# The queries of a two-layer attention kernel spread over the heads in four GpSimd instructions, and VectorE's two chains taken link by link in turns

## The chip, the cores and the metric

One Trainium2 chip. The kernel runs on 8 of its cores at once, each with 4 of the 32 batches and a copy of the weights. The time is that of the slowest core, in device microseconds. Five engines are spoken of: TensorE (PE in the profile, its weight loads PEld), VectorE (DVE), ScalarE (ACT), GpSimd (POOL) and SyncE (SP), which here only issues transfers (DMA).

## What is computed

Per batch: 100 tokens of width 128, a context of 1444 rows of width 96. Two layers, each of cross attention with 16 heads of 8 columns and a feed-forward part, each added with a tanh gate.

```
x = x + tanh(g0) * xattn0(layernorm(x), ctx)     # softmax over 1444 keys, 16 heads
x = x + tanh(g1) * ffn0(layernorm(x))            # 16 experts gate q, k, v and o of one causal head of 64
x = x + tanh(g2) * xattn1(layernorm(x), ctx)
x = x + tanh(g3) * ffn1(x)                       # layernorm, 2 of 8 experts by a router, and a shared one
```

## The kernel before, in words

There are eight **passes** of attention on a core (2 layers x 4 batches), and `pipeline` runs them in eleven **steps** from -2 to 8. In each step four passes are under way at once: the one in main (scores, exp, values), the one that is coming (maxima of its scores, its values V), the one being prepared (keys K, queries X and Q, first products N) and the one that has ended (output projection). Steps 1 to 4 also normalise and gate the tokens of a batch for the first mixture (`gated_batch`), steps 2 to 5 compute it, steps 5 to 8 normalise and route for the second mixture (`routed_batch`), which is a block of its own at the end (`mixture_of_experts`, from 472 us on).

A step has 48 positions (`UNITS`, s = 0 to 47). At each position each engine does its part of one unit of scores, then what the table `USERS` puts there. All of it goes through four PSUM slots in turn: TensorE fills one when it has been read, ScalarE or VectorE empties it. The order on each engine is fixed in the program; engines wait for each other by semaphores only. The positions that matter here: M products to 33, FX at 19, FL at 26, X at 28, Q at 30, T at 38, N products from 39.

**Maxima.** For each of 13 tiles of 128 rows of spread-out queries (Qm: 16 heads x 100 queries, zero outside the own head) TensorE makes three products with the rounded keys (L957): M for the coming pass, N, the first four tiles, for the one being prepared. VectorE reduces them (L717, L721), and after the last one (M 38, position 33) writes mmax (L725). TensorE transposes that (T, L961); VectorE splits it (`shifts`, L735 to L739), SyncE writes it out (L474, mscr) and reads it back into Qp (L476), which the scores of the next step wait for.

**Queries.** The norm (`normalise_queries`) begins at position 16, X transposes it (L964), Q projects it (L967), L748 adds the bias and scales (q32). Then GpSimd spreads it: `spread_queries` (L519), one instruction of 128 x 1600 elements, which multiplies q32 by the mask of heads into Qm and raises `qm_ok` by one. Meanwhile VectorE splits q32 into three bf16 parts (`query_parts`, L753 to L756), which SyncE writes out (L467). GpSimd's other work: splitting the keys (`split_keys`, L506 to L511), before the spread in steps 0 to 5 and behind it in steps -2 and -1, and scaling the experts' inputs by the gate (L529, `scale_experts`, four instructions, behind the spread in steps 1 to 4).

**SyncE's queue** in each step: `pack` of the coming pass (12 transfers of Qp, 6 of Kp), `shift_rows`, `write_queries`, `write_keys` (L461, waits for the split of the keys). In the trace the transfers of one queue come in this order.

**Chains.** Work of VectorE in which each instruction needs the one before is a generator. `linked` issues an instruction, yields, and on the next call waits for its semaphore. `under_way` is one list of such chains; `advance(PACE)`, called at the end of every position with PACE = 2, takes two links of the first chain in it, and goes over to the next chain when one ends. `finish` runs the list until a named chain is over. The chains: the tokens' norm (10 links and fxn, L270; begun at 12), its norms for the gate (9, at 12), the queries' norm (10 and xq, at 16), the gate (L275 to L282 and L791; 9 links, at 26), its weights (L797 to L800, at 29), the parts of the queries (L753 to L756, at 30). In a gating step they run in this order, the norm of the queries from position 21, the parts from 32. The layer norms share their scratch tiles (`ln_work`).

Of the kernel before, what the change touches and what calls it, by code (L numbers as in the profile page):

```python
# [21 lines left out]
B = BATCHES // CORES  # L22
NQ, D = 100, 128
NK, DC = 1444, 96
H = 16
HD = D // H
TOK = B * NQ
P = 128
# [45 lines left out]
def _parts(sizes):  # L74
# [28 lines left out]
    (30, "Q", 0), (36, "RL", 0), (T_AT, "T", 0), (40, "FT", 0), (43, "FT", 1), (43, "FT", 2), (45, "FT", 3))  # L103
XS_PARTS = 4

PACE = 2
# [104 lines left out]
def rounded(ap):  # L211
    return ap.bitcast(F32R)
# [90 lines left out]
def pipeline(nc, env, ap, moe_w):  # L303
# [13 lines left out]
    with st:  # L317
# [11 lines left out]
        root_bits = sb("root_bits", [NQ, 1], mybir.dt.int32)  # L329
        ln_work = (stat, mv, var, rstd, root_bits, root_t)  # L330
        xq, xqT, q32, qr = sb("xq", [NQ, D]), sb("xqT", [D, NQ]), sb("q32", [D, NQ]), sb("qr", [D, NQ])
        qs = sb("qs", [D, 3, NQ], BF16)
# [15 lines left out]

        rxn = sb("rxn", [NQ, D])
        rnm, rex, rsum = sb("rnm", [NQ, 1]), env["rex"], env["rsum"]  # L350
# [42 lines left out]
        ones, ssq, desc_i = xsT[:, 0:P], env["ssq"], env["desc_i"]  # L393
        sim_r, sim_t, sim_bits = sb("sim_r", [D, FE]), sb("sim_t", [D, FE]), sb("sim_bits", [D, FE], mybir.dt.int32)
        W_LOADS = 16 * 3
# [40 lines left out]
        with nc.Block() as block:  # L436
# [63 lines left out]
            def _(pool):  # L500
# [13 lines left out]
                def spread_queries(step, j):  # L514

                    wait_read(pool, step, "Q")
                    if j >= 2:
                        pool.wait_ge(m_ready, j - 1)
                    nc.gpsimd.tensor_tensor(rounded(Qm[:, j % 2, 0:MROWS].rearrange("p (h c) -> p h c", h=H)),  # L519
                                            bm(q32[:], H), bc(heads_of, NQ), ALU.mult).then_inc(qm_ok, 1)  # L520

# [137 lines left out]
            def _(dve):  # L659
# [17 lines left out]

                under_way = []

                def begin(name, stage):  # L680
                    under_way.append((name, stage))

                def advance(steps):
                    for _ in range(steps):
                        while under_way and next(under_way[0][1], True):
                            under_way.pop(0)

                def finish(name):
                    while any(name == n for n, _ in under_way):
                        advance(1)  # L690

# [49 lines left out]
                def queries(step):  # L741

                    j = prep(step)
                    wait_full(dve, step, "Q")
                    if j >= 1:
                        dve.wait_ge(qm_ok, j)
                        dve.wait_ge(q_out, 16 * j)
                    now_read(nc.vector.tensor_scalar(q32[:], slot_of(step, "Q")[:, 0:NQ], bq_sb[:, j // B:j // B + 1],  # L748
                                                     HD ** -0.5, ALU.add, ALU.mult), step, "Q")
# [70 lines left out]
                def normalise_routed(b):  # L820

                    last = yield from layer_norm(nc, linked, x_sb[:, cols(b, D)], rxn[:], ln_work, again=True)
                    last.then_inc(rx_ok, 1)

                def normalise_queries(step):
                    j = prep(step)
                    if j >= 1:
                        wait_read(dve, step - 1, "X")
                    last = yield from layer_norm(nc, linked, x_sb[:, cols(j % B, D)], xq[:], ln_work)
                    last.then_inc(qx_ok, 1)  # L830
# [7 lines left out]
                def normalise_directions():  # L838

                    yield from inverse_root(nc, linked, sim_r[:], ssq[:], sim_bits[:], sim_t[:])  # L840
                    yield from linked(nc.vector.tensor_tensor(sim_n, sim_n, sim_r[:], ALU.mult))
                    dve.wait_ge(gates_ok, 2)
                    yield from linked(nc.vector.tensor_scalar_add(gs, gs, 1.0))
                    yield from linked(nc.vector.reciprocal(gs, gs))
# [92 lines left out]
            def _(pe):  # L937
                def fill(step, kind, i):
# [14 lines left out]
                    elif kind in "MN":  # L953
                        part = THIRD_OF[i % NTH]
                        pe.wait_ge(qm_ok, j + 1)
                        pe.wait_ge(k_round, NTH * j + part + 1)
# [56 lines left out]
                    elif kind == "FO":  # L1013
                        for n in range(EP):
                            if n % 4 == 0:
                                wait_read(pe, step, "FM", n // 4)
                            last = nc.tensor.matmul(slot[0:NQ, 0:D], mixT[:, cols(n, NQ)], woe_sb[:, n, :],
                                                    start=(n == 0), stop=(n == EP - 1))
                    elif kind == "RX":
                        pe.wait_ge(rx_ok, j + 1)  # L1020
                        last = nc.tensor.transpose(slot[:, 0:NQ], rxn[:], ident[0:NQ, 0:NQ])
                    elif kind == "RL":
                        wait_read(pe, step, "RX")
                        last = nc.tensor.matmul(slot[0:NQ, 0:E], xg[:, cols(j, NQ)], rt, start=True, stop=True)
# [383 lines left out]
```

## Time and profile before

| | |
|---|---|
| median of 3 runs | 547.47 us (545.54 to 548.53) |
| profiled execution | 544.8 us; span of its slowest core (7) 543.0 us |
| spans of the eight cores | 532.8 to 543.0 us, granted clock 0.918 to 0.940 |
| TensorE, matmuls | 442.6 us busy (82%), 5222 |
| VectorE | 347.8 us busy (64%), 980 instructions |
| ScalarE | 302.8 us busy (56%) |
| GpSimd | 151.3 us busy (28%), 127 instructions |
| transfers | 41.6 MB, mean 77 GB/s |

Times are those of core 7, from the start of its span. A row of the timeline merges neighbours of the same line; its last bracket is the idle time of the engine just before and what ended it ("issue": nothing that the profile shows). PEclk is the granted clock of TensorE as a share of full speed, 1.00 for 2.4 GHz and 0.50 for 1.2 GHz.

The kernel's stages on the core: loads and first preparation to 65 us, six steps (0 to 5) from there to about 384 with some 50 to 60 us each, the last ones to 472, the second mixture to the end.

### The profile page before, as it was taken

How to read it: one execution, taken by the hardware profiler on the slowest of the kernel's cores; microseconds unless marked ns; L12 is line 12 of the kernel's file. 1: busy time of each engine (PE TensorE's matmuls, PEld its weight loads, DVE VectorE, ACT ScalarE, POOL GpSimd, SP SyncE). 2: the span in 40 equal slices, each digit the busy share in tenths (PEclk: the TensorE clock that was granted, in tenths of full speed). 3: DMA queues.
4: the chain of work that ended last, by engine and by line, in shares of the span. 5: the costliest groups of instructions: out<-in, count | busy, mean ns of one | idle time of the engine just before them, and what ended most of it. 6: DMA issues, size and time to landing. Idle time of an engine off the chain costs nothing. (4 is left out here: it accounts for less than half of the span.)

```text
span 543.0 us, 13871 instructions; the slowest of 8 cores (532.8 to 543.0 us)
## 1 busy us (share of the span) xinstructions
PE 442.6 (82%) x5222; PEld 327.1 (60%) x5222; DVE 347.8 (64%) x980; ACT 302.8 (56%) x692; POOL 151.3 (28%) x127
## 2 busy tenths in 40 slices
PE   1594389798889887988799979979995788499996
PEld 0362257565667666856576757666673556368774
DVE  3898276568873878385946795567872322587663
ACT  0352285485764676455566665647883859255331
POOL 1727260225231604070504340342000022045410
PEclk9996597797989998998899999989997969699999
DMA  8839749139425902490039403850376780000000
GB/s 168 235 93 115 111 76 117 16 102 117 52 92 70 106 3 81 67 117 7 2 101 118 51 2 97 108 63 2 98 93 80 226 258 2 0 2 1 1 0 17
DMA packets 25129, 41.63 MB, mean 77 GB/s; under 512 B 11807, under 2 KB 12863, under 8 KB 24935
## 3 DMA queue, kind: packets, MB, share of 16 engines
q1 hardware_dynamic: 25063, 40.73, 43.8%
q8 instruction: 43, 0.70, 0.6%
q14 instruction: 23, 0.19, 0.2%
HBM read 30.82 MB, written 9.77 MB: 75 GB/s over the span
## 5 line engine op out<-in xcount | busy, mean ns | idle before, releaser
L631 ACT ACTIVATE probs<-scores 128x400 f32<-128x400 f32 (+1 forms) x384 | 177.8, 507 | 106.7 <-PE scores L1037 105.6
L957 PE MATMUL slot<-k_r,Qm 128*128 128x480 f32 (+1 forms) x312 | 142.6, 494 | 10.7 <-DVE k_r L701 4.7
L1037 PE MATMUL scores<-Qp,Kp 99*128 99x200 bf16 (+1 forms) x768 | 127.2, 266 | 13.8 <-DMA Qp<-mscr 8.6
L717 DVE TENSOR_REDUCE mx<-slot 128x1 f32<-128x484 f32 x104 | 68.4, 658 | 77.6 <-PE slot L957 77.2
L1051 PE MATMUL o_ps<-probs,V 128*9 128x100 f32 (+1 forms) x3072 | 93.1, 264 | 16.1 <-issue 16.1
L1037 PEld LDWEIGHTS scores<-Qp,Kp 99*128 99x128 bf16 (+1 forms) x768 | 62.4, 107 | 61.4 <-issue 32.3
L1051 PEld LDWEIGHTS o_ps<-probs,V 128*9 128x9 f32 (+1 forms) x3072 | 66.7, 95 | 36.4 <-issue 25.0
L957 PEld LDWEIGHTS slot<-k_r,Qm 128*128 128x128 f32 x312 | 62.6, 208 | 23.5 <-DVE mx L721 9.7
L611 ACT ACTIVATE over<-slot 128x480 f32<-128x480 f32 x104 | 60.1, 578 | 21.5 <-PE slot L957 21.4
L721 DVE CUSTOM_DVE_ANT_0 over<-slot,over 128x480 f32<-128x480 f32 x104 | 67.7, 651 | 5.6 <-PE slot L957 5.4
L506 POOL TENSOR_TENSOR key_space<-key_space 128x480 f32<-128x480 f32 (+1 forms) x24 | 26.6, 1109 | 127.0 <-DVE key_space L705 127.0
L519 POOL TENSOR_TENSOR Qm<-q,columns 128x1600 fp32r<-128x1600 f32 x8 | 23.0, 2872 | 120.6 <-DVE q L748 120.6
L946 PE MATMUL slot<-ctx,wkv 96*128 96x480 f32 (+1 forms) x48 | 25.8, 625 | 10.9 <-PEq L396 10.9
L951 PE MATMUL slot<-wkv,ctx 96*128 96x128 f32 (+1 forms) x192 | 32.2, 294 | 2.2 <-DVE mx L717 2.2
L951 PEld LDWEIGHTS slot<-wkv,ctx 96*128 96x128 f32 (+1 forms) x192 | 29.7, 202 | 5.0 <-DVE mx L717 3.1
L1201 ACT ACTIVATE silu<-clip 128x400 f32<-128x400 f32 x33 | 17.7, 536 | 24.9 <-DVE clip L1248 24.8
L573 ACT ACTIVATE V<-slot 128x256 f32<-128x256 f32 (+1 forms) x48 | 18.9, 394 | 20.6 <-PE slot L951 20.5
L511 POOL TENSOR_TENSOR key_space<-key_space 128x480 bf16<-128x480 f32 (+1 forms) x24 | 28.7, 1196 | 1.9
L508 POOL TENSOR_TENSOR key_space<-key_space 128x480 bf16<-128x480 f32 (+1 forms) x24 | 27.1, 1131 | 0.0
L1166 PE MATMUL y_ps<-hT,key_space 128*128 128x400 f32 x64 | 27.0, 508 | 0.0
L1261 DVE TENSOR_TENSOR hT<-silu,up_ps 128x400 f32<-128x400 f32 x29 | 16.5, 568 | 9.5 <-PE up_ps L1082 9.4
L566 ACT ACTIVATE key_space<-slot,columns 128x480 f32<-128x480 f32 (+1 forms) x24 | 15.8, 661 | 10.2 <-PE slot L946 10.0
(227 smaller groups left out, 609.9 us busy)
## 6 DMA issues: line engine op xcount, KB each, us to landing
Kp<-kscr SPq DMA_DIRECT2D x48, 361.0 KB
kscr<-key_space SPq DMA_DIRECT2D x8, 1083.0 KB, 5.6
expert_space<-in_f_wgu SPq DMA_DIRECT2D x1, 4096.0 KB, 17.4
ctx<-in_ctxT SPq DMA_DIRECT2D x4, 541.5 KB, 15.7
expert_space<-in_f_w SPq DMA_DIRECT2D x1, 2048.0 KB, 20.5
Qp<-qscr SPq DMA_DIRECT2D x96, 12.5 KB
qscr<-qs SPq DMA_DIRECT2D x8, 75.0 KB, 2.7
rows<-in_rows SPq DMA_DIRECT2D x1, 266.0 KB, 8.8
```

Source lines behind the costliest of these rows:

```text
L506: nc.gpsimd.tensor_tensor(kr[:, third], k32[:, third], ks[:, 0, third], ALU.subtract).then_inc(k_res, 1)
L508: nc.gpsimd.tensor_tensor(ks[:, 1, third], k32[:, third], ks[:, 0, third], ALU.subtract).then_inc(k_res, 1)
L511: nc.gpsimd.tensor_tensor(ks[:, 2, third], kr[:, third], ks[:, 1, third], ALU.subtract).then_inc(k_split, 1)
L611: done = nc.scalar.activation(over[:, (MT * j + tile) % 2, :], src[:, 0:NPAIR], ACT.Relu)
L631: nc.scalar.activation(probs[0:w, n % NP_], scores[0:w, n % NE, 0:QW], ACT.Exp).then_inc(exped, 1)
L717: now_read(nc.vector.tensor_reduce(mx[:, 0, i:i + 1], src[:, 0:CUT[1]], AX.X, ALU.max), step, kind, n)
L721: now_read(nc.vector.tensor_tensor_reduce(more, src[:, 0:NPAIR], more, 1.0, -3.0e38, ALU.add, ALU.max, mx[:, 1, i:i + 1]), step, kind, n)
L951: last = nc.tensor.matmul(slot[0:KW[t], c:c + D], ctx_sb[:, j % B, KS[t]:KS[t] + KW[t]], wv_sb[:, j // B, :], start=True, stop=True)
L957: last = nc.tensor.matmul(slot[:, 0:CUT[part + 1] - CUT[part]], rounded(Qm[:, j % 2, cols(i // NTH, P)]), rounded(k_r[:, j % 2, CUT[part]: ...
L1037: last = nc.tensor.matmul(scores[0:KW[n], unit % NE, cols(a, 2 * NQ)], Kp[0:ROWS + SH, nb, g, KS[n]:KS[n] + KW[n]], Qp[0:ROWS + SH, nb, co ...
L1051: last = nc.tensor.matmul(o_ps[32 * a:32 * a + HD + 1, cols(q, NQ)], V[0:KW[n], j % 2, n, 4 * q + a, :], probs[0:KW[n], unit % NP_, cols(a ...
L1166: nc.tensor.matmul(y_ps[:, 0:TOK], sdn if e == E else wdn[:, e, c, :], hT[:, k % NB, :], start=(k == 0), stop=(k == NC - 1)).then_inc(down ...
```

## The change

1. `spread_queries` makes four instructions of 400 elements (4 heads each) in place of one of 1600, each raising `qm_ok` by one. Who waited for n spreads now waits for 4n (`queries`), and TensorE's M and N products wait for the quarters that hold the tile's rows.
2. `under_way` becomes two lists: "queries" (the norm of the queries and their parts) and "tokens" (everything else). Of the two links of a position the first is taken from the queries' list and the second from the tokens'; where one list is empty both come from the other. A call that finds its chain ended goes on to the next chain of the same list, as before; where that list has none left, nothing is issued for it. `finish` runs its own list only.
3. The norm of the queries gets its own scratch (`lnq_work`); the scratch of the experts' directions (`sim_r`, `sim_t`, `sim_bits`) is laid over `rxn`.

The order of links in a gating step by this: position 16 takes the first of the queries' norm and the ninth of the tokens'; fxn comes at 18 instead of 17; the norms for the gate end at 26, before FL is used; at 30 stand L753 and L282, at 31 L754 and L791, at 32 L755 and L797, at 33 (behind mmax) L756 and L798.

```diff
+QM_PARTS = 4
+        lnq_work = (sb("q_stat", [NQ, 6]), sb("q_mv", [NQ, 2]), sb("q_var", [NQ, 1]), sb("q_rstd", [NQ, 1]),
+                    sb("q_bits", [NQ, 1], mybir.dt.int32), sb("q_root", [NQ, 1]))
...
-        rxn = sb("rxn", [NQ, D])
+        rxn_space = sb("rxn", [P, D])
+        rxn = rxn_space[0:NQ, :]
...
-                    nc.gpsimd.tensor_tensor(rounded(Qm[:, j % 2, 0:MROWS].rearrange("p (h c) -> p h c", h=H)),
-                                            bm(q32[:], H), bc(heads_of, NQ), ALU.mult).then_inc(qm_ok, 1)
+                    for n in range(QM_PARTS):
+                        some = cols(n, H // QM_PARTS)
+                        dst = rounded(Qm[:, j % 2, cols(n, MROWS // QM_PARTS)].rearrange("p (h c) -> p h c", h=H // QM_PARTS))
+                        nc.gpsimd.tensor_tensor(dst, bm(q32[:], H // QM_PARTS), bc(heads_of[:, some], NQ), ALU.mult)\
+                          .then_inc(qm_ok, 1)
...
-                under_way = []
+                under_way = {"queries": [], "tokens": []}
+                LIST_OF = {"queries": "queries", "parts": "queries"}
 
                 def begin(name, stage):
-                    under_way.append((name, stage))
+                    under_way[LIST_OF.get(name, "tokens")].append((name, stage))
+
+                def advance_one(stages):
+                    while stages and next(stages[0][1], True):
+                        stages.pop(0)
 
                 def advance(steps):
-                    for _ in range(steps):
-                        while under_way and next(under_way[0][1], True):
-                            under_way.pop(0)
+
+                    for n in range(steps):
+                        first, second = under_way["queries"], under_way["tokens"]
+                        if n % 2:
+                            first, second = second, first
+                        advance_one(first if first else second)
...
-                        dve.wait_ge(qm_ok, j)
+                        dve.wait_ge(qm_ok, QM_PARTS * j)
...
-                        pe.wait_ge(qm_ok, j + 1)
+                        pe.wait_ge(qm_ok, QM_PARTS * j + -(-min((i // NTH + 1) * P, MROWS) // (MROWS // QM_PARTS)))
```

## Rows read from the trace of the kernel before

**Rows 1.** The page, part 5: one group of GpSimd instructions, with its columns
```profile
L519 POOL TENSOR_TENSOR Qm<-q,columns 128x1600 fp32r<-128x1600 f32 x8 | 23.0, 2872 | 120.6 <-DVE q L748 120.6
```

**Rows 2.** Waits of TensorE from 65 to 470 us: total us, times, longest
```profile
PE slot L961 <- DVE mmax L725: 12.8, 5, 2.8
```

**Rows 3.** Instructions of one line: duration in ns, least/median/most, first and last start
```profile
L529 POOL TENSOR_TENSOR expert_space<-fxn,rw x16: 1033/1046/1058, 149.8 to 325.2; 100x512 f32<-100x512 f32 x16
...
L791 DVE SCALAR_TENSOR_TENSOR mask<-chosen,idle,mask x4: 2794/2795/2798, 145.6 to 318.0; 100x16 f32<-100x16 f32 x4
```

**Rows 4.** Timeline of step 1: start, duration, engine, line, tiles, count, idle before
```profile
145.49 2.86 POOL L519 TENSOR_TENSOR Qm<-q,columns 128x1600 fp32r<-128x1600 f32 x1 [14.90 <-DVE q L748]
...
149.74 0.65 DVE L721 CUSTOM_DVE_ANT_0 over<-slot,over 128x480 f32<-128x480 f32 x1
149.78 4.07 POOL L529 TENSOR_TENSOR expert_space<-fxn,rw 100x512 f32<-100x512 f32 x4 [1.43 <-DVE rw L800]
...
150.43 0.18 DVE L725 TENSOR_REDUCE mmax<-mx 128x13 f32<-128x26 f32 x1
150.53 0.42 DVE L754 TENSOR_TENSOR qr<-q,qs 128x100 f32<-128x100 f32 x1
...
150.76 0.37 PE L961 MATMUL slot<-ident,mmax 128*13 128x128 f32 x1 [2.82 <-DVE mmax L725]
...
150.98 0.93 DVE L755 CAST qs<-qr 128x100 bf16<-128x100 f32 x1
...
152.24 1.52 PE L1051 MATMUL o_ps<-probs,V 128*9 128x100 f32 x32
```

**Rows 5.** Timeline of step 4, from the transpose of the maxima on
```profile
323.13 0.27 PE L961 MATMUL slot<-ident,mmax 128*13 128x128 f32 x1 [2.84 <-DVE mmax L725]
...
323.96 0.87 PE L1051 MATMUL o_ps<-probs,V 128*9 128x100 f32 x32
...
326.55 0.64 DVE L717 TENSOR_REDUCE mx<-slot 128x1 f32<-128x484 f32 x1
...
327.24 1.06 PE L957 MATMUL slot<-k_r,Qm 128*128 128x484 f32 x2 [0.20 <-DVE mx L717]
```

**Rows 6.** Busy time by stretch: length, engines in order, PEclk, DMA, GB/s
```profile
152.00:156.00 4.00, 4.00 (x50) 3.03 (x49) 3.62 (x9) 2.23 (x6) 1.86 (x2) 0.74 0.01 3
324.00:328.00 4.00, 3.19 (x47) 2.11 (x47) 3.86 (x10) 2.52 (x7) 2.23 (x3) 1.00 0.05 7
```

**Rows 7.** Timeline of step 5
```profile
375.29 2.89 POOL L519 TENSOR_TENSOR Qm<-q,columns 128x1600 fp32r<-128x1600 f32 x1 [15.97 <-DVE q L748]
...
379.89 0.18 DVE L725 TENSOR_REDUCE mmax<-mx 128x13 f32<-128x26 f32 x1
...
380.22 0.27 PE L961 MATMUL slot<-ident,mmax 128*13 128x128 f32 x1 [1.44 <-DVE mmax L725]
```

**Rows 8.** Timeline of step 0, TensorE
```profile
100.05 1.19 PE L1051 MATMUL o_ps<-probs,V 128*9 128x100 f32 x24 [3.57 <-issue]
```

**Rows 9.** Timeline of step 4, layer norm of the tokens and its transpose
```profile
300.75 0.18 DVE L264 BATCH_NORM_AGGREGATE mv<-stat 100x2 f32<-100x6 f32 x1
...
301.45 0.15 DVE L268 TENSOR_SCALAR var<-mv 100x1 f32<-100x1 f32 x1
...
305.90 0.35 DVE L270 TENSOR_SCALAR fxn<-x_sb,mv,rstd 100x128 f32<-100x128 f32 x1
...
306.36 0.14 PEld L980 LDWEIGHTS slot<-ident,fxn 100*128 100x128 f32 x1 [0.31 <-DVE mx L721]
```

**Rows 10.** Timeline of the start, steps -2 and -1
```profile
30.35 0.38 SPq L461 DMA_DIRECT2D kscr<-key_space  x1
...
52.88 0.35 SPq L474 DMA_DIRECT2D mscr<-mT  x1
...
62.51 0.25 SPq L476 DMA_DIRECT2D Qp<-mscr  x1
...
65.42 0.49 PE L1037 MATMUL scores<-Qp,Kp 99*128 99x200 bf16 x2 [8.59 <-DMA Qp<-mscr]
```

More of the change, by code:

```diff
@@ L393, in pipeline @@
         ones, ssq, desc_i = xsT[:, 0:P], env["ssq"], env["desc_i"]
-        sim_r, sim_t, sim_bits = sb("sim_r", [D, FE]), sb("sim_t", [D, FE]), sb("sim_bits", [D, FE], mybir.dt.int32)
+        sim_r, sim_t = rxn_space[:, cols(0, FE)], rxn_space[:, cols(1, FE)]
+        sim_bits = rxn_space[:, cols(2, FE)].bitcast(mybir.dt.int32)
         W_LOADS = 16 * 3
@@ L674, in linked @@
                     dve.wait_ge(chain, mine)
-                under_way = []
+                under_way = {"queries": [], "tokens": []}
+                LIST_OF = {"queries": "queries", "parts": "queries"}
                 def begin(name, stage):
-                    under_way.append((name, stage))
+                    under_way[LIST_OF.get(name, "tokens")].append((name, stage))
+                def advance_one(stages):
+                    while stages and next(stages[0][1], True):
+                        stages.pop(0)
                 def advance(steps):
-                    for _ in range(steps):
-                        while under_way and next(under_way[0][1], True):
-                            under_way.pop(0)
+                    for n in range(steps):
[3 more added lines that the diff above has]
+                        advance_one(first if first else second)
                 def finish(name):
-                    while any(name == n for n, _ in under_way):
-                        advance(1)
+                    stages = under_way[LIST_OF.get(name, "tokens")]
+                    while any(name == n for n, _ in stages):
+                        advance_one(stages)
                 NEEDED = {"X": "queries", "FX": "tokens", "RX": "tokens", "FL": "norms", "FA": "pairs"}
@@ L820, in normalise_routed @@
                 def normalise_routed(b):
-                    last = yield from layer_norm(nc, linked, x_sb[:, cols(b, D)], rxn[:], ln_work, again=True)
+                    last = yield from layer_norm(nc, linked, x_sb[:, cols(b, D)], rxn, ln_work, again=True)
                     last.then_inc(rx_ok, 1)
@@ L828, in normalise_queries @@
                         wait_read(dve, step - 1, "X")
-                    last = yield from layer_norm(nc, linked, x_sb[:, cols(j % B, D)], xq[:], ln_work)
+                    last = yield from layer_norm(nc, linked, x_sb[:, cols(j % B, D)], xq[:], lnq_work)
                     last.then_inc(qx_ok, 1)
@@ L838, in normalise_directions @@
                 def normalise_directions():
-                    yield from inverse_root(nc, linked, sim_r[:], ssq[:], sim_bits[:], sim_t[:])
-                    yield from linked(nc.vector.tensor_tensor(sim_n, sim_n, sim_r[:], ALU.mult))
+                    yield from inverse_root(nc, linked, sim_r, ssq[:], sim_bits, sim_t)
+                    yield from linked(nc.vector.tensor_tensor(sim_n, sim_n, sim_r, ALU.mult))
                     dve.wait_ge(gates_ok, 2)
@@ L1020, in fill @@
                         pe.wait_ge(rx_ok, j + 1)
-                        last = nc.tensor.transpose(slot[:, 0:NQ], rxn[:], ident[0:NQ, 0:NQ])
+                        last = nc.tensor.transpose(slot[:, 0:NQ], rxn, ident[0:NQ, 0:NQ])
                     elif kind == "RL":
```

## The prediction

> **What bounds the kernel now.** I read the page first. Its part 5 shows the spread of the queries (L519) eight times, 2.87 us each [rows 1]: one GpSimd instruction per pass of attention. The chain that ended last lies in the second mixture only, after 472 us, and says nothing of the stages that the change touches. So I read the waits of TensorE between 65 and 470 us: the transpose of the maxima (T, L961) waited for VectorE's mmax five times, 12.8 us in all [rows 2]. The timeline says why. In step 1 the spread runs from 145.49 to 148.35, and inside it one VectorE instruction on 100x16 elements (L791) lasts 2.79 us, as it does in all four steps that gate [rows 3, 4]; it ends at 148.38, with the spread. The same thing is seen with the scaling of the experts, four GpSimd instructions of 1.05 us (L529): L754 begins at 150.53 and ends at 150.95, just behind the first of them (149.78 + 1.05 = 150.83), and L755, from 150.98, ends at 151.91, behind the second [rows 3, 4]. So a VectorE instruction of this kind waits until the running GpSimd instruction ends and then goes ahead of the next one. Reductions out of PSUM (L717, 0.64 us) don't wait, but stand behind the one that does. What follows: mmax is late, TensorE stands 2.82 us before T in step 1 [rows 4], 2.84 in step 4 [rows 5], 1.44 in step 5 [rows 7], and in step 1 its clock is then granted at 0.74 over four microseconds (partly 1.2 GHz), while in step 4 the same idle time left it at 1.00 (2.4 GHz) [rows 6].
>
> **1. Four instructions instead of one.** The price of a quarter isn't in the trace. Lower bound: 2.86 / 4 = 0.72 us, no fixed part. Upper bound: 1.05 us, the 512 elements of L529 [rows 3]. Between them I take the line through both sizes: (2.86 - 1.05) / (1600 - 512) = 1.67 ns an element, so 400 elements take 1.05 - 0.19 = 0.86 us. Four of L529 took 4.07 instead of 4 x 1.05 [rows 4], so they overlap by 0.04: quarters end 0.86, 1.68, 2.50 and 3.32 us after the start. The spread gets longer by 0.46 us. Its users N wait until step position 39, behind T, and are not held.
>
> **2. The gating steps (1 to 4).** It matters how many VectorE instructions that contend lie between the query (Q, position 30) and mmax (33). Before: L791 alone meets the spread. After, the turns put these there, in order: L753, L282, reduction L717, L754, L791, L755, L797, then L721 and mmax. L282 ends behind quarter 1 (+0.96), L717 runs meanwhile, L754 ends behind quarter 2 or, because L717 holds it to +1.5, at about +1.8, L791 behind quarter 3 (+2.6), L755 behind quarter 4 (+3.4), L797 at +3.6; L721 starts at +3.5 and mmax 0.69 later (149.74 to 150.43 [rows 4]), at +4.2. Before it was at 150.43 - 145.49 = +4.94. Gain 0.74 us a step: much less than the 2.8 that the row of L791 suggests, because now four instructions queue where one did. Steps 1 to 3: 3 x 0.74 = 2.2. In step 4 something else came last: the shifts behind T stood behind L754 to L756, which the expert scaling held, so that reduction L717 began at 326.55 and TensorE took its slot at 327.24 [rows 5]. After the change those three are out of the way before; the scaling starts about 1 us later (L800 at +5.2, start 323.15), holds L738 and L739 to 325.3, and L717 starts there. Gain 1.25. In steps 1 to 3 this doesn't add: TensorE at the low clock was busy throughout [rows 6].
>
> **3. Steps 0 and 5.** Step 5 has no gate. L754, L755 and L756 meet quarters 1, 3 and 4, L721 starts at +3.4, mmax at +4.06, where it was +4.60 (379.89 - 375.29): gain 0.54, all of it inside the 1.44 of idle time [rows 7]. In step 0 the spread is as harmful to VectorE, but TensorE stood anyway for 3.57 us in the middle of a block of o_ps matmuls, with no releaser, until 100.05 [rows 8]. Gain 0.
>
> **4. The turns.** From position 16 on, the norm of the queries takes every second link, and that of the tokens ends one position later. The transpose FX (position 19) waits for fxn and had an idle time of 0.31 us before it [rows 9], so it has no slack. New ahead of fxn stand a link like L264 (0.18) and one like L268 (0.15): 0.33 us [rows 9], in four steps: loss 1.3. What turns save (a link needn't wait for its own predecessor: mmax to L754 start to start is 0.10 for an instruction of 0.18, L754 to L755 0.03 behind its end [rows 4]) is 0.1 us a pair; between 17 and 30 VectorE mostly waits for TensorE, so I take nothing; the end on the other side is some 10 pairs x 4 steps x 0.1 = 4 us of gain. The moved links themselves (same number, other places) cost nothing beside. Two sets of norm scratch and the tiles laid over rxn: nothing, they are in use at different times.
>
> **5. The start.** GpSimd spreads the first queries and then splits the keys without a pause; the split's end releases the write of the keys at 30.35, behind which on SyncE's queue stand twelve Qp and six Kp transfers. m_split is ready at 52.88, but its write, queued behind the Kp transfers, has landed only at 62.51; then comes the read, and scores start at 65.42 [rows 10]. So of the two results of a split spread, VectorE's earlier release of the first products disappears in 9.6 us of slack, and GpSimd's 0.46 is paid: loss 0.5. Bounds: 0 and 1.2 (4 x 1.05 - 0.12 - 2.86). The second spread (44.4 us) lies in the same slack, both ways. This queue's later passes have no such wait for DMA in the chain of TensorE.
>
> **6. The clock.** Steps 1 to 3 lose time after the idle stretch at the low clock: in step 1 from 150.76 to 152 and (1 - 0.74) / 0.5 of the next four, 3.3 us. A block of 32 o_ps matmuls takes 1.52 us then and 0.87 in step 4 [rows 4, 5], so the same work would take 3.3 x 0.87 / 1.52 = 1.9, 1.4 less. 2.84 us idle kept the clock in step 4, 1.44 in step 5. With 2.1 us I count on one of three being spared: 1.4 us.
>
> **The sum.** -2.2 - 1.25 - 0.54 + 1.3 + 0.5 = -2.2, with the clock -3.6 us. Made against the profiled execution (span 543.0, time 544.8): 541.2. That execution is 2.7 under the median of the three; the change is put on the median: 547.47 - 3.6 = **543.9 us**. If a quarter is 0.1 us longer, the four ends are 0.4 later in six places (five steps and the start): 24 us for each us of a quarter. At 0.72 the sum is 3.4 better, at 1.05 4.6 worse.
>
> **Rivals.** A, slower: the quarters cost what L529's instructions cost, 1.05 us. Then the fourth ends at +4.08 and mmax comes at +4.95, as before: the gain of point 2 is gone. The start pays 1.2, FX 1.3, step 5 adds 0.2: +2.7, about 550.3. It decides from 0.95 us a quarter on, where the sum of points 1 to 5 is zero. For it speaks the row of L529, with two spread-out inputs too; against it that the large instruction is cheaper by the element.
> B, the full gain: VectorE meets only the first quarter, because the others pass between its instructions. mmax at +3.0 in five steps, 1.9 x 5 = 9.5, all three low clocks spared 4.2, less 1.8 for FX and start: -12, about 535.5. Against it: L755 waited for the second instruction of L529 right after L754 waited for the first [rows 4].
> C, no change: the gain is taken up on the way, as step 0 takes it: waits of TensorE without releaser come again in later steps, and none of the low clocks is spared: between -2 and +1, about 547.
> D, the split does nothing for VectorE since the four are issued back to back and keep it out: mmax about 0.5 later in five steps, +4, 551.5. Against it: L754 ended between two instructions of L529 [rows 4]. The Trainium skill (SBUF — State Buffer, section "Who interferes with whom") says that of a VectorE instruction with two SBUF inputs and a GpSimd one the first to issue holds the shared ports for its whole length and the other is blocked. Read so that quarters already queued count as first, this rule is D and would make the time 551.5 instead of 543.9; read for one instruction at a time it is the forecast, and the rows of L754 and L755 agree with the second reading.
>
> **How the numbers follow.** A measurement of this kernel tells about 0.5% (2.7 us) from no change, hence the bounds of the chances. Forecast (range 540.5 to 546.5) 0.48, A 0.15, B 0.12, C 0.22, D 0.03. Two thirds of the forecast and all of B are faster by over 0.5%: 0.44. Slower: D and two thirds of A, 0.13, to which 0.02 of C goes: 0.15. Within: 0.41. The range is 538 to 550.5: it takes in the quarter of 0.72 us (543.9 - 3.4 = 540.5) with the other low clocks spared (2.8), and A; B is mostly left out.
>
> **What would show it.** L519 32 times at 0.86 us; L791, L754 and L755 in steps 1 to 5 under 1 us each instead of 2.8; mmax 4.2 us after the spread's start; idle before L961 near 2.1 us in steps 1 to 4 and 0.9 in step 5; 0.6 before L980; first scores at 65.9; PEclk 1.00 after one more of the stalls. I am wrong if a quarter is near 1.05, if L282 and L797 don't wait, or if the waits without releaser grow.

## The result, and the profile after

The changed kernel takes 537.49 us (median of 4 runs, 536.14 to 539.61) against 546.50 for the kernel before in the same comparison: ratio 0.9852, 95% interval 0.9816 to 0.9889. Two later comparisons of the same kernel gave 0.9869 (0.9804 to 0.9934) and 0.9839 (0.9802 to 0.9876). I had forecast 543.9: faster, as it came, but the gain is 9.0 us (8.1 by the ratio) where I had 3.6. The median lies 0.5 us below my range of 538 to 550.5; on the base that I reckoned from it is inside (547.47 x 0.9852 = 539.4). Some executions show a lower granted clock on one die or both and take longer: medians are over all executions, ratios and intervals over the others alone. The profiled execution took 537.9 us; its slowest core, 0, has a span of 536.1 us.

Lines moved: the spread L519 is L527, the scaling L529 is L537, the reductions L717 and L721 are L734 and L738, mmax L725 is L742, the shifts L735 to L739 are L752 to L756, q L748 is L765, the transpose T L961 is L978, the parts of the queries L753 to L756 are L770 to L773, the gate's L282 and L791 are L283 and L808, the weights' L797 to L800 are L814 to L817, FX L980 is L997, L987 (transposes of the scaled experts) is L1004, L957 (M and N products) is L974, the o_ps matmuls L1051 are L1068. In the kernels e4, e6, e7 and e12 below every line stands one further (T is L979).

The page after, part 5, the group that answers to [rows 1]:

```profile
L527 POOL TENSOR_TENSOR Qm<-q,columns 128x400 fp32r<-128x400 f32 x32 | 26.9, 869 | 120.7 <-DVE q L765 120.7
```

The waits of TensorE from 65 to 470 us after (total, times, longest), which answer to [rows 2]:

```profile
PE o_ps L1068 <- issue: 15.7, 6, 6.5
...
PE slot L978 <- DVE mmax L742: 7.6, 4, 1.9
```

Step 1 after, core 0, as [rows 4] before:

```profile
143.77 3.38 POOL L527 TENSOR_TENSOR Qm<-q,columns 128x400 fp32r<-128x400 f32 x4 [14.82 <-DVE q L765]
...
143.85 0.82 DVE L283 SCALAR_TENSOR_TENSOR chosen<-cand,gmx,chosen 100x16 f32<-100x16 f32 x1
144.60 0.65 DVE L734 TENSOR_REDUCE mx<-slot 128x1 f32<-128x484 f32 x1
145.17 0.41 DVE L771 TENSOR_TENSOR qr<-q,qs 128x100 f32<-128x100 f32 x1
145.50 0.82 DVE L808 SCALAR_TENSOR_TENSOR mask<-chosen,idle,mask 100x16 f32<-100x16 f32 x1
146.24 0.20 DVE L772 CAST qs<-qr 128x100 bf16<-128x100 f32 x1
146.36 0.82 DVE L814 TENSOR_TENSOR fex<-fex,mask 100x16 f32<-100x16 f32 x1
147.10 0.65 DVE L738 CUSTOM_DVE_ANT_0 over<-slot,over 128x480 f32<-128x480 f32 x1
...
147.79 0.18 DVE L742 TENSOR_REDUCE mmax<-mx 128x13 f32<-128x26 f32 x1
...
148.12 0.29 PE L978 MATMUL slot<-ident,mmax 128*13 128x128 f32 x1 [1.90 <-DVE mmax L742]
```

The quarters, which the row merges, end at +0.88, +1.69, +2.52 and +3.38 us. L283 lasts to the end of the first, L771 to just behind that of the second, L808 to that of the third, L814 to that of the fourth: four instructions of VectorE, each held by one quarter. All four have both inputs in SBUF. Casts from SBUF to SBUF are held too when they meet GpSimd (L772 in e1 below, 0.93 us against 0.20 here). Instructions that read a PSUM slot are not: L734 keeps its 0.65 us, L752 and L753 their 0.27 and 0.28. L772 begins at +2.47, just ahead of a quarter's end, and slips through in 0.20 us. mmax stands at +4.02 (147.79 - 143.77), before at +4.94, and TensorE's idle time ahead of T is 1.90 us where it was 2.82.

Step 5 after, as [rows 7]:

```profile
372.36 3.35 POOL L527 TENSOR_TENSOR Qm<-q,columns 128x400 fp32r<-128x400 f32 x4 [17.80 <-DVE q L765]
372.56 0.79 DVE L771 TENSOR_TENSOR qr<-q,qs 128x100 f32<-128x100 f32 x1
...
373.85 0.29 DVE L772 CAST qs<-qr 128x100 bf16<-128x100 f32 x1
374.17 0.83 DVE L773 TENSOR_TENSOR qs<-qr,qs 128x100 bf16<-128x100 f32 x1
374.92 0.65 DVE L738 CUSTOM_DVE_ANT_0 over<-slot,over 128x480 f32<-128x480 f32 x1
...
375.61 0.18 DVE L742 TENSOR_REDUCE mmax<-mx 128x13 f32<-128x26 f32 x1
...
375.94 0.27 PE L978 MATMUL slot<-ident,mmax 128*13 128x128 f32 x1
```

Here only two instructions (L771, L773) are held; mmax stands at +3.25 (before +4.60), and T waits for nothing.

**Where the 9 us are.** In the profiles everything lies between the first and the last scores: 392.0 us before, 382.7 after (mean of the eight cores). Ahead of it and behind it nothing moved (64.3 and 82.5 us before, 64.7 and 82.5 after). Of the 9.3 us, 5.9 are idle time of TensorE (53.5 to 47.6), and 3.4 are time in which it is busy with the same matmuls. The second part is the clock. Busy time by stretch, the four microseconds from T on in steps 1 to 4, kernel before, core 3 (columns as in [rows 6], PEclk third from the end):

```profile
147.30:151.30 4.00, 3.40 (x49) 2.27 (x49) 3.83 (x9) 2.10 (x5) 3.10 (x4) 1.00 0.00 0
206.78:210.78 4.00, 4.00 (x45) 2.94 (x46) 3.83 (x9) 1.47 (x3) 3.10 (x4) 0.57 0.02 4
265.43:269.43 4.00, 4.00 (x45) 2.88 (x46) 3.83 (x9) 1.54 (x3) 3.10 (x4) 0.58 0.00 0
320.96:324.96 4.00, 4.00 (x42) 2.79 (x43) 3.83 (x9) 1.55 (x3) 3.10 (x4) 0.50 0.00 0
```

And the same stretches of a kernel with shorter stalls (e5 below, core 3):

```profile
142.86:146.86 4.00, 3.66 (x50) 2.48 (x50) 3.83 (x11) 2.83 (x7) 3.75 (x5) 1.00 0.01 2
197.57:201.57 4.00, 3.64 (x50) 2.48 (x50) 3.83 (x11) 2.76 (x7) 3.75 (x5) 1.00 0.03 6
...
307.21:311.21 4.00, 3.65 (x50) 2.48 (x50) 3.83 (x11) 2.77 (x7) 3.75 (x5) 1.00 0.01 2
```

At 0.50 TensorE runs at 1.2 GHz throughout, at 1.00 at 2.4. Of the 32 such stretches (4 steps, 8 cores) 29 are below 1.00 before, 18 after and none in e5. Two more profiles of the changed kernel (e3 and e8 below) have 24 and 17, so such a count differs by up to 7 between executions of one kernel, and the busy time for the same matmuls is 1.8 and 4.2 us under that of before, where it is 3.4 here. Not all of the clock's part lies behind these stalls: from the spread of step 5 to the last scores the low-clock time fell from 16.6 to 11.1 us, though no core's clock fell behind the T of step 5 in either kernel, and no run shows why.

### The profile page after: what moved, and what is told of

Same layout as the page of the kernel before. It is cut to its first block and busy times, and to the rows that moved or that the text cites. A ratio compares the mean times of both kernels' runs of the same rounds, so it can differ in the third digit from the quotient of the medians.

```text
span 536.1 us, 13894 instructions; the slowest of 8 cores (523.4 to 536.1 us)
## 1 busy us (share of the span) xinstructions
PE 444.8 (83%) x5222; PEld 328.8 (61%) x5222; DVE 331.3 (62%) x980; ACT 302.8 (56%) x692; POOL 155.4 (29%) x151
## 5 line engine op out<-in xcount | busy, mean ns | idle before, releaser
L974 PE MATMUL slot<-k_r,Qm 128*128 128x480 f32 (+1 forms) x312 | 143.3, 496 | 8.2 <-DVE k_r L718 2.9
L734 DVE TENSOR_REDUCE mx<-slot 128x1 f32<-128x484 f32 x104 | 68.4, 658 | 90.6 <-PE slot L974 90.4
L1068 PE MATMUL o_ps<-probs,V 128*9 128x100 f32 (+1 forms) x3072 | 92.4, 262 | 15.7 <-issue 15.7
L1068 PEld LDWEIGHTS o_ps<-probs,V 128*9 128x9 f32 (+1 forms) x3072 | 65.8, 94 | 36.1 <-issue 24.7
L974 PEld LDWEIGHTS slot<-k_r,Qm 128*128 128x128 f32 x312 | 63.0, 210 | 20.0 <-DVE mx L738 7.8
L738 DVE CUSTOM_DVE_ANT_0 over<-slot,over 128x480 f32<-128x480 f32 x104 | 67.7, 651 | 5.3 <-PE slot L974 5.0
L527 POOL TENSOR_TENSOR Qm<-q,columns 128x400 fp32r<-128x400 f32 x32 | 26.9, 869 | 120.7 <-DVE q L765 120.7
L963 PE MATMUL slot<-ctx,wkv 96*128 96x480 f32 (+1 forms) x48 | 26.2, 634 | 11.2 <-PEq L401 11.2
L574 ACT ACTIVATE key_space<-slot,columns 128x480 f32<-128x480 f32 (+1 forms) x24 | 15.8, 662 | 11.2 <-PE slot L963 11.1
```

The lines of the kernel that those rows point to most:

```text
L734: now_read(nc.vector.tensor_reduce(mx[:, 0, i:i + 1], src[:, 0:CUT[1]], AX.X, ALU.max), step, kind, n)
L738: now_read(nc.vector.tensor_tensor_reduce(more, src[:, 0:NPAIR], more, 1.0, -3.0e38, ALU.add, ALU.max, mx[:, 1, i:i + 1]), step, kind, n)
L974: last = nc.tensor.matmul(slot[:, 0:CUT[part + 1] - CUT[part]], rounded(Qm[:, j % 2, cols(i // NTH, P)]), rounded(k_r[:, j % 2, CUT[part]: ...
L1068: last = nc.tensor.matmul(o_ps[32 * a:32 * a + HD + 1, cols(q, NQ)], V[0:KW[n], j % 2, n, 4 * q + a, :], probs[0:KW[n], unit % NP_, cols(a ...
```

## The experiments

They ran in four groups (e1 to e4, e5 to e8, e9 to e11, e12), each on one chip with the kernel before beside it (medians 543.8 to 544.7 us). "Idle" below is TensorE's idle time in the 9.5 us from the spread's start that VectorE or GpSimd ended, mean of the 32 gating steps.

**e1: the split alone.** One list of chains in the old order.

```diff
-                LIST_OF = {"queries": "queries", "parts": "queries"}
+                LIST_OF = {}
```

> The four quarters alone; all chains in one list again, in the order of the kernel before. Theory (the quarters carry the gain, the turns put more contending instructions into the spread): in steps 1 to 4 only L791, L797 and L753 meet quarters, so mmax comes about 3.3 us after the spread's start (4.0 in the changed kernel, 4.94 before), the idle time before T is 1.1 to 1.3 us, no extra wait at FX; 2 to 4 us faster than the changed kernel, ratio to before 0.975 to 0.982. Rival (the turns carry part of the gain, since a link no longer waits for its own predecessor): slower than the changed kernel by 2 us or more, ratio 0.988 to 0.995.

Measured: 541.36 us, ratio 0.990 (0.984 to 0.996). My theory missed: the ratio lies in the rival's range. But its interval overlaps those of the changed kernel, so the times alone don't show that the turns carry part of the gain. The trace (core 3, of the slowest of these executions, 545.4 us) shows what the theory had left out, though L808 met the first quarter alone and mmax came at +3.23:

```profile
146.55 4.07 POOL L537 TENSOR_TENSOR expert_space<-fxn,rw 100x512 f32<-100x512 f32 x4
146.58 1.12 DVE L771 TENSOR_TENSOR qr<-q,qs 128x100 f32<-128x100 f32 x1
146.81 0.27 PE L978 MATMUL slot<-ident,mmax 128*13 128x128 f32 x1 [1.11 <-DVE mmax L742]
147.74 0.93 DVE L772 CAST qs<-qr 128x100 bf16<-128x100 f32 x1
148.70 1.01 DVE L773 TENSOR_TENSOR qs<-qr,qs 128x100 bf16<-128x100 f32 x1
149.64 0.27 DVE L752 TENSOR_SCALAR mT<-slot 13x128 bf16<-13x128 f32 x1
149.94 0.28 DVE L753 SCALAR_TENSOR_TENSOR mr<-slot,mT 13x128 f32<-13x128 f32 x1
150.28 0.56 PE L1004 MATMUL slot<-ident,expert_space 100*128 100x100 f32 x4 [1.20 <-DVE mr L753]
```

The gate's weights are ready early, GpSimd starts to scale at +3.30, and the three parts of the queries meet it, one per instruction. The shifts L752 and L753 stand behind them, and TensorE, spared 1.7 us ahead of T, waits 1.20 us for them at L1004. A new wait took the place of the one removed. In return FX waits for 0.10 us where the changed kernel has 1.51 (first to last scores, mean of the cores).

**e2: the turns alone.**

```diff
-QM_PARTS = 4
+QM_PARTS = 1
```

> The turns alone; the spread is one instruction again. Theory: L282 is blocked for the whole 2.8 us and the other links follow it, mmax about 5.0 us after the spread's start, idle before T 2.9 us, 0.15 to 0.3 us more before FX; same as before or 0.5 to 2 us slower, ratio 1.000 to 1.004. Rival (turns save waits of links): 2 us or more faster, ratio under 0.996.

Measured: 541.55 us, ratio 0.9943 (0.992 to 0.9965): the time is the rival's; no row shows its mechanism. L283 lasts 2.84 us behind the whole spread, but the parts have run before the scaling, mmax is at +4.66 and the idle ahead of T is 2.54 us instead of 2.83. FX pays (1.64 us of waits instead of 0.46, first to last scores, mean of the cores). So the sum of the waits that the turns touch is about zero, as I had reckoned; but low-clock stretches fall from 29 to 25, the low-clock time from 3.7 to 3.0 us a step (a difference that two executions of one kernel also show). That and the idle account for about 1.8 of the 3.0 us between the spread of step 1 and that of step 5; the rest I could not place; waits without a releaser are 1.2 us shorter, but they differ as much (13.5 to 14.7 us) among the three profiles of the changed kernel.

**e3: both, again.** The changed kernel, unaltered.

> The changed kernel once more, on the chip of the other three. Both theories: ratio 0.982 to 0.989; mmax 4.0 us after the spread's start, idle before T 1.9 us in steps 1 to 4 and none in step 5.

Measured: 537.9 us, ratio 0.9869 (0.9804 to 0.9934). The product of e1 and e2, 0.990 x 0.9943 = 0.984, is within it, but so is e1 alone: whether the two parts add up stays undecided.

**e4: the maxima first.** No links at positions 30 to 32, so that the last two maxima stand ahead of the held instructions.

```diff
+HOLD = (30, 31, 32)
-                        advance(PACE)
+                        advance(0 if step >= 0 and s in HOLD else PACE)
```

> The changed kernel, but VectorE takes no link at positions 30, 31 and 32 of steps 0 on, and so meets no quarter before mmax; the links follow behind it. Theory: mmax 2.0 to 2.4 us after the spread's start, idle before T under 0.4 us; the shifts behind it come later (scaling of the experts starts near +4.5), so that 1 to 2 us of the idle time returns at the N products behind T. Steps 1 to 4 gain 0.3 to 1.5 us each over the changed kernel: 1 to 6 us faster than it. Rival (the idle time is only moved): same as the changed kernel within 1 us.

Measured: 537.46 us, ratio 0.9872 (0.9824 to 0.992), as the changed kernel. The idle ahead of T is gone, 1.9 us in four steps; two others came, for the scaled experts and for a maximum behind them (waits of TensorE from 65 to 470 us, core 3):

```profile
PE slot L1005 <- POOL expert_space L538: 3.3, 4, 0.8
PE slot L975 <- DVE mx L735: 3.2, 6, 1.0
```

**The theory then.** (1) A VectorE instruction with both inputs in SBUF, or a cast from SBUF to SBUF, that arrives while a GpSimd instruction runs lasts to the end of that one, so its price is the length of one GpSimd instruction. (2) The turns help because the parts of the queries pass before the scaling starts, and the shifts are not late. (3) What remains is the clock. The intervals from here on are narrower.

**e5: eight instructions.**

```diff
-QM_PARTS = 4
+QM_PARTS = 8
```

> The changed kernel with the spread in eight instructions instead of four. From 2.86 us for one and 3.38 us for four, each further instruction costs 0.17 us, so eight take 4.07 us, 0.51 us each. My theory (a VectorE instruction of two inputs that meets a spread instruction lasts until that one ends, so its price goes with the length of one spread instruction): the three blocked VectorE instructions ahead of the last maximum shrink from 0.8 us to 0.5 us each, the last maximum comes at +3.2 us after the spread's start instead of +4.0, the idle ahead of the product L978 falls from 1.9 to 1.1 us in steps 1 to 4, ratio to the kernel before 0.978 to 0.983. Rival (VectorE gives up a fixed share of time to GpSimd, however the work is cut): the last maximum stays at +4.0 or later, since the spread is longer, idle 1.9 us or more, ratio 0.985 to 0.992.

Measured: 532.62 us, ratio 0.9757 (0.972 to 0.9795). Core 3:

```profile
139.36 3.98 POOL L527 TENSOR_TENSOR Qm<-q,columns 128x200 fp32r<-128x200 f32 x8 [15.86 <-DVE q L765]
139.44 0.49 DVE L283 SCALAR_TENSOR_TENSOR chosen<-cand,gmx,chosen 100x16 f32<-100x16 f32 x1
...
140.90 0.48 DVE L808 SCALAR_TENSOR_TENSOR mask<-chosen,idle,mask 100x16 f32<-100x16 f32 x1
...
141.43 0.49 DVE L814 TENSOR_TENSOR fex<-fex,mask 100x16 f32<-100x16 f32 x1
...
142.53 0.18 DVE L742 TENSOR_REDUCE mmax<-mx 128x13 f32<-128x26 f32 x1
...
142.86 0.27 PE L978 MATMUL slot<-ident,mmax 128*13 128x128 f32 x1 [1.05 <-DVE mmax L742]
```

0.49 us each where it was 0.82, mmax at +3.17, idle 1.05: point 1 holds to a few hundredths. The ratio lies below my range, though its interval reaches into it. None of the 32 stretches is below full clock, which the expectation does not name.

**e6: hold, without turns.** On top of e4:

```diff
-                LIST_OF = {"queries": "queries", "parts": "queries"}
+                LIST_OF = {}
```

> Spread in four, no turns (one list of links in the old order), and no links run at positions 30 to 32, so that VectorE takes the last two maxima first. My theory of what the turns bring: without them the weights rw are done before the query parts, GpSimd's scaling starts at once, and the three parts L772 to L774 are blocked for about 1 us each behind it, ahead of the shifts L753 and L754, for which TensorE waits at L1005. So the idle ahead of L979 is 0 here, but the wait for mr at L1005 is 2.0 to 2.3 us in steps 1 to 4, and the time is that of the split without turns: ratio 0.987 to 0.992. Rival (the turns gain in some other place, and the idle ahead of L979 is what counts): wait for mr under 1 us and the ratio of the held kernel with turns, 0.980 to 0.986.

Measured: 549.25 us, ratio 1.0071 (1.0043 to 1.010): slower than the kernel before. The mechanism is point 2, larger than expected (core 3):

```profile
147.28 4.07 POOL L538 TENSOR_TENSOR expert_space<-fxn,rw 100x512 f32<-100x512 f32 x4 [0.78 <-DVE rw L818]
147.35 1.09 DVE L772 TENSOR_TENSOR qr<-q,qs 128x100 f32<-128x100 f32 x1
148.47 0.93 DVE L773 CAST qs<-qr 128x100 bf16<-128x100 f32 x1
149.44 1.01 DVE L774 TENSOR_TENSOR qs<-qr,qs 128x100 bf16<-128x100 f32 x1
...
151.01 0.93 PE L1005 MATMUL slot<-ident,expert_space 100*128 100x100 f32 x4 [2.95 <-DVE mr L754]
```

2.95 us in place of the 2.0 to 2.3 I gave, and behind it the clock is below 1.00 in all 32 steps, for 5.3 us of low-clock time a step where the kernel before has 3.7. The same spread in four, the same hold: only the order of links differs from e4, and it costs some 11 us.

**e7: hold, and the transposes of the scaled experts later.** On top of e4, in the table of users:

```diff
-(40, "FT", 0)
+(42, "FT", 0)
```

> The held kernel with turns, and the first transposes of the scaled experts (L1005) at position 42 instead of 40. In the held kernel TensorE idles 0.81 us there for GpSimd's first quarter of the scaling and 0.49 us for a maximum behind it, in steps 1 to 4. If these idles are what keeps the held kernel from being faster than the changed one, both shrink to under 0.5 us in sum, and the time is 2 to 3 us under that of the changed kernel: ratio 0.977 to 0.982. Rival (the idle only moves to the following transposes or to the maxima, as when the hold took away 1.9 us and 1.3 us came back): 1 us or more per step stays, ratio 0.983 to 0.988.

Measured: 538.48 us, ratio 0.9872 (0.9836 to 0.9908): no gain, the rival was right. The 0.81 us for the scaling went, and the wait for the maximum grew from 0.50 to 1.42 us; low stretches 22.

**e8: both, a third time.**

> The changed kernel again, on the same chip and in the same rounds as the three others: 0.983 to 0.989, the idle ahead of L978 1.91 us in steps 1 to 4 and 0 in step 5.

Measured: 536.38 us, ratio 0.9839 (0.9802 to 0.9876), idle ahead of T 1.91 us.

**e9: eight for the spread, eight for the scaling.** On top of e5; TensorE waits for two eighths where it waited for a quarter:

```diff
-XS_PARTS = 4
+XS_PARTS = 8
-                        pe.wait_ge(xs_ok, XS_PARTS * j + i + 1)
+                        pe.wait_ge(xs_ok, XS_PARTS * j + XS_PARTS // 4 * (i + 1))
```

> The spread in eight instructions with turns, and the scaling L537 in eight instructions instead of four too. With the spread in eight, the shifts' two last links L755 and L756 lasted 0.67 and 1.03 us against quarters of the scaling (1.02 us each), and the next maximum came so late that TensorE idled 0.34 us for it. If the length of one GpSimd instruction is what holds VectorE, L755 and L756 last under 0.6 us each, the 0.34 us goes in steps 1 to 4 (some 1.2 us in all): ratio 0.970 to 0.976. Rival: the scaling as a whole gets longer by 0.5 us and its first quarter later, and TensorE waits for that instead: ratio 0.976 to 0.980.

Measured: 531.28 us, ratio 0.9758 (0.9737 to 0.978). L755 and L756 last 0.24 and 0.60 us instead of 0.67 and 1.03, and the 0.34 us of idle is gone. No wait for the longer scaling (4.67 us) came. The interval doesn't part it from e5.

**e10: the split without turns, the scaling in eight.** On top of e1, the same edit as e9's.

> The spread in four without turns (one list of links), with the scaling L537 in eight instructions instead of four. My theory of what the turns bring: without them the query parts L771 to L773 run behind the start of the scaling and last as long as its instructions, 1.12, 0.93 and 1.01 us, ahead of the shifts, for which TensorE waits 1.20 us. With instructions of half the length they last 0.5 to 0.6 us each, the shifts come about 1.3 us earlier, and the waits of 1.20 us for mr and 0.20 us for mx vanish in steps 1 to 4: 4 to 5 us without any turns, ratio 0.980 to 0.985. Rival (the turns gain elsewhere, or the query parts are held for the scaling's whole length): shifts at the same place, ratio 0.988 to 0.993.

Measured: 535.79 us, ratio 0.9857 (0.9832 to 0.9881), between the two ranges, nearer to my theory's. The lines say which is right (core 3):

```profile
142.02 4.69 POOL L537 TENSOR_TENSOR expert_space<-fxn,rw 100x256 f32<-100x256 f32 x8
142.05 0.69 DVE L771 TENSOR_TENSOR qr<-q,qs 128x100 f32<-128x100 f32 x1
...
142.78 0.51 DVE L772 CAST qs<-qr 128x100 bf16<-128x100 f32 x1
143.32 0.59 DVE L773 TENSOR_TENSOR qs<-qr,qs 128x100 bf16<-128x100 f32 x1
...
144.47 0.56 PE L1004 MATMUL slot<-ident,expert_space 100*128 100x100 f32 x4
...
146.29 1.06 PE L974 MATMUL slot<-k_r,Qm 128*128 128x484 f32 x2 [0.66 <-DVE mx L734]
```

The parts shrink to some six tenths, the wait of 1.20 us for mr vanishes without any turns, and 0.47 us of it comes back at the next maximum, behind L755 and L756. The ratio is the changed kernel's, so shorter scaling instructions can stand in for the turns. But with less idle than in e8 and no low stretch, steps 1 to 4 take no less time (table below), and what eats that isn't found.

**e11: sixteen.**

```diff
-QM_PARTS = 4
+QM_PARTS = 16
```

> The changed kernel with the spread in sixteen instructions. Each further one costs some 0.16 us, so all sixteen take 5.3 us, 0.33 us each. The last maximum comes at +2.7 us, idle ahead of L978 0.6 us; but the scaling, which is behind the spread on GpSimd, starts at +5.3 us instead of +4.2, and TensorE waits about 1 us for it at L1004. My theory: in sum no less idle than with eight, ratio 0.976 to 0.982. Rival (only the length of one instruction counts): better than eight, under 0.975.

Measured: 533.82 us, ratio 0.980 (0.978 to 0.982), as my theory had it. The idle ahead of T falls to 0.25 us (expected 0.6), and TensorE waits at L1004 for GpSimd, for 1.4 us a step (expected 1), since its scaling stands behind a spread of 5.21 us (core 3, from 65 to 470 us):

```profile
PE slot L1004 <- POOL expert_space L537: 5.6, 4, 1.4
...
PE slot L978 <- DVE mmax L742: 1.0, 4, 0.3
```

What it loses against e5 need not lie there. From first to last scores both take 378.7 us in the profiles; the first scores come 1.5 us later (66.0 us against 64.5), behind a first spread of 5.7 us that lasts 4.5 in e5.

**e12: all of it.** On top of e9, the same edit as e4's.

> Turns, spread in eight, scaling in eight, and no links at positions 30 to 32, so that the last two maxima run first. By the idle of TensorE alone: nothing ahead of L979, the weights rw done at about +4.0 us after the spread's start, the spread at +3.98, so two eighths of the scaling are ready at +5.2 us, where TensorE (at +4.85 in the held kernels before) waits some 0.4 us; no wait for the next maximum. In sum 0.4 us per step in steps 1 to 4 instead of 1.05 in the kernel without the hold: 2.6 us faster than that one, ratio 0.969 to 0.973. Rival (the hold has a price of its own outside this stretch, since both held kernels with turns so far took 0.987 at 1.3 and 1.4 us of idle, where the kernel with 1.39 us and no hold took 0.976): 0.977 to 0.985, though the idle is as small as expected.

Measured: 533.94 us, ratio 0.9783 (0.9753 to 0.9813). The idle is 0.72 us a step, less than in any other kernel (expected 0.4), and the time is the rival's; its interval meets e9's. Less idle in this stretch did not buy time. Between first and last scores TensorE is idle for 43.6 us in all, in e9 for 42.3; 1.2 us of this are waits without a releaser, no more than two profiles of one kernel differ by. So a price of the hold itself is not shown.

**The runs side by side.** Idle and low-clock time per gating step (the latter in the 20 us from the spread's start, a share c of the clock counted as 2 x (1 - c)), low stretches of 32 (below full clock within 12 us behind T), and the distance from step 1's spread to step 5's, mean of the cores, all from one profile of each kernel and three of the change; the ratios with their intervals stand above:

| kernel | idle us | low-clock us | low stretches | steps 1 to 4, us | ratio |
|---|---|---|---|---|---|
| before | 2.85 | 3.66 | 29 | 231.0 | 1 |
| e6 hold, no turns | 3.01 | 5.30 | 32 | 233.4 | 1.0071 |
| e2 turns alone | 2.61 | 3.01 | 25 | 228.0 | 0.9943 |
| e1 split alone | 2.53 | 2.92 | 18 | 230.4 | 0.990 |
| the change (result) | 2.03 | 2.02 | 18 | 224.2 | 0.9852 |
| the change (e3) | 1.95 | 2.70 | 24 | 224.5 | 0.9869 |
| the change (e8) | 2.04 | 1.91 | 17 | 223.2 | 0.9839 |
| e10 scaling 8, no turns | 1.78 | 0 | 0 | 224.0 | 0.9857 |
| e11 sixteen | 1.65 | 0 | 0 | 218.9 | 0.980 |
| e7 hold, FT later | 1.42 | 2.77 | 22 | 225.1 | 0.9872 |
| e5 eight | 1.41 | 0 | 0 | 220.3 | 0.9757 |
| e4 hold | 1.31 | 1.34 | 11 | 222.0 | 0.9872 |
| e9 eight and eight | 1.05 | 0 | 0 | 217.1 | 0.9758 |
| e12 eight, eight, hold | 0.72 | 0 | 0 | 218.4 | 0.9783 |

A line fitted to the fifth column is 214.8 + 0.91 x idle + 0.37 x low-clock time, each over the four steps, with standard errors of 0.28 and 0.11 on the two factors; it leaves at most 2.7 us (e10). By it a microsecond of idle costs some 0.9 and one at the low clock some 0.4. For the change (mean of its three profiles against before): 4 x 0.84 x 0.91 = 3.1 us by idle, 4 x 1.45 x 0.37 = 2.1 by the clock; together 5.2 of the 7.0 measured. This division is fitted, not shown by a run that moves one of the two alone. The best kernels are e5 and e9, some 0.8% under the change by their ratios (532.62 and 531.28 us beside 536.38 for e8).

## Why the prediction was right in direction and short in size

**The mechanism (parts "What bounds" and 2) was right.** VectorE is held to the end of the running GpSimd instruction and goes ahead of the next: L283 lasts 2.84, 0.82, 0.49 and 0.33 us with one, four, eight and sixteen. By the Trainium skill (SBUF — State Buffer, section "Who interferes with whom") the first to issue holds the shared ports for its whole length; the traces agree if that is read for one instruction at a time. Rival D is out: queued quarters don't keep VectorE out. Rivals A and C are out too: a quarter is 0.87 us, not 1.05, and the gain wasn't taken up on the way. Rival B's time (12 us of gain) is nearer to the measured 9.0 than my 3.6, but its mechanism didn't happen: VectorE met all four quarters, and mmax came at +4.02, not +3.0.

**The quarter, step 1:** 0.869 us measured, 0.86 forecast; the whole 3.38 instead of 3.32.

**Steps 1 to 4, step 2:** mmax at +4.02, forecast +4.2; gain 0.92 us a step, forecast 0.74. I let L755 (now L772) meet a quarter of its own; it shared the third with L808. The extra 0.51 us that I gave to step 4 for the slot behind the shifts isn't there: that wait, 0.19 us in all per core before, was too rare.

**Steps 5 and 0, step 3, mis-sized:** 1.43 us in step 5, forecast 0.54, since the cast again met hardly any quarter and T has no idle left. In step 0 the kernel before had 0.7 us ahead of T (mean of the cores) that are gone; on core 7, which I read, there were none. In sum the waits for mmax fell by 5.7 us (13.3 to 7.6), forecast 3.5.

**FX, step 4:** 1.0 us lost (0.46 to 1.51), forecast 1.3. **What the turns save** I had put at nothing. In TensorE's waits that is so in e2, but it was the wrong question: beside the split they are worth the 1.20 us of e1, less 0.8 ahead of T, in each gating step, and less 1.4 at FX in all. That leaves little idle time saved, and the intervals of e1 and e3 don't tell a further gain from none. The clear case for the order is e6 against e4. I had seen the parts pass out of the scaling's way, and counted it for step 4 alone, as if the old order would have stayed harmless with an earlier scaling.

**The start, step 5:** first scores 0.2 us later in the mean of three profiles of the change (-0.2 to +0.4), forecast 0.5; the wait for the first Qp grew from 7.7 to 11.2 us on the mean core, which is the earlier first products disappearing in slack, as forecast.

**The clock, step 6, mis-sized:** I read one core and let one of its three low stretches be spared, 1.4 us. Over the cores 3.6 of 4 steps were low and 2.1 to 3.0 stayed; TensorE's busy time for the same matmuls fell by 3.4 us (1.8 in e3, 4.2 in e8). With the waits without releaser (15.7 to 14.7, which I took as unchanged) these terms make the 9.3 us: -5.7 for mmax, +1.0 for FX, -1.0 without releaser, -0.2 other, -3.4 clock.

## What to carry to other kernels

Where VectorE works beside GpSimd, the length of one GpSimd instruction is the price that each VectorE instruction of the contending kind pays, so cut long GpSimd work until its own growth (here 0.16 us for each further instruction) holds up its next user: eight was better than four (0.9757 against 0.9839), and sixteen no better than eight (0.980; the intervals touch). Count the VectorE instructions that arrive during GpSimd's work, all of GpSimd's work in that stretch, and ask what the removal of one stall makes arrive earlier. Price a stall of TensorE with the clock behind it, read over all cores, not with its idle time alone.

## What was not expected of the hardware

The clock falls in steps that one core's rows don't show. With the idle just ahead of T at 2.83 and 2.54 us, 29 and 25 of 32 stretches behind it were below full clock, and at 1.91 us 18, 24 and 17 in three profiles of the same kernel; at 1.11 us and under, none in the first four microseconds. But length isn't all: behind the 1.43 us of step 5, before, the clock fell on none of the eight cores, but with the longest idle at 1.42 us (e7, ahead of a product L975) 22 were low behind it, with 1.22 us (e1, ahead of L1004) 18, with 0.81 and 0.50 us (e4) 11, and with 1.40 us (e11, ahead of L1004) and 1.11 and 0.67 us (e10) none. What tells these apart stays open; no run changed it alone. Also open are 1.2 us of the turns' gain (e2), and why e10 and e12 take longer than their idle suggests.
